# First u product by column halves, the second from split operands; an earlier Gram correction; the last output product in two parts

## The diff under test

At the start the banks of the first u are taken in the order k = 0, 2, 1, 3. The even ones (first 512 columns) stay f32 matmuls; the odd ones (last 512 columns) are made in three passes from split parts. For that ScalarE copies Wu's high part first and then the high parts of ctx's last 512 columns, GpSimd subtracts their low parts, and VectorE makes Wu's low part ahead of the statistics of x. ScalarE's whole-row copies of the first ctx, wanted only for their row sums, now go to `zT_hi` and `zT_lo`. VectorE corrects the first Gram matrix between the two splits of the second batch's ctx. At the end the last bank's product is made as two parts of 256 columns in two banks, each with an add and a store of its own.

```diff
@@ scalar
+            def first_c_high(t):
+                act.wait_ge(c_in[1], 16)
+                act.activation(c_hi[:, t, HALF:D], c_sb[0][:, t, HALF:D], ACT.Copy).then_inc(first_hi_s, 1)
...
             act.activation(Wu_first[:, :, :], z_ps[0][:, :].rearrange("p (t c) -> p t c", t=T), ACT.Copy).then_inc(wu_s, 1)
+            act.wait_ge(wu_s, 1)
+            act.activation(Wu_hi[:, :, :], Wu_first[:, :, :], ACT.Copy).then_inc(wu_hi_s, 1)
+            for t in range(T):
+                first_c_high(t)
             c_high(0, 0)
             c_high(1, 0)
             act.wait_ge(norms_in, 16)
             act.activation(tg[:, :], norms_sb[:, 0:2], ACT.Tanh).then_inc(tanh_done, 1)
-            act.wait_ge(wu_s, 1)
-            act.activation(Wu_hi[:, :, :], Wu_first[:, :, :], ACT.Copy).then_inc(wu_hi_s, 1)
@@ gpsimd
+            for t in range(T):
+                pool.wait_ge(first_hi_s, t + 1)
+                pool.tensor_tensor(c_lo[:, t, HALF:D], c_sb[0][:, t, HALF:D], c_hi[:, t, HALF:D].bitcast(f32),
+                                   ALU.subtract).then_inc(first_lo_s, 1)
             x_root(0)
@@ vector
+            dve.wait_ge(wu_hi_s, 1)
+            dve.tensor_tensor(Wu_lo[:, :, :], Wu_first[:, :, :], Wu_hi[:, :, :].bitcast(f32),
+                              ALU.subtract).then_inc(wu_lo_s, 1)
             x_stats(0)
...
-            dve.wait_ge(wu_hi_s, 1)
-            dve.tensor_tensor(Wu_lo[:, :, :], Wu_first[:, :, :], Wu_hi[:, :, :].bitcast(f32),
-                              ALU.subtract).then_inc(wu_lo_s, 1)
             u_statistics(0)
-            for t in range(T):
-                dve.wait_ge(c_hi_s, per_tile(1, t))
-                dve.tensor_tensor(c_lo[:, t, :], c_sb[1][:, t, :], c_hi[:, t, :].bitcast(f32),
-                                  ALU.subtract).then_inc(c_lo_s, 1)
+            second_c_low(0)
             gram_fix(0)
             group_deviation(0)
+            second_c_low(1)
...
-            for k in range(1, USES):
+            for k in range(1, USES - 1):
                 add_out(k, NB - 1)
+            for i in range(2):
+                last_add(i)
@@ tensor
-                for k in range(USES):
+                for k in first_uses():
...
                     for c in range(T):
-                        last = pe.matmul(w_ps[k][:, :], Wu_first[:, c, t * P:(t + 1) * P], c_sb[0][:, c, cols],
-                                         start=(c == 0), stop=(c == T - 1))
+                        if k % NH == 0:
+                            last = pe.matmul(w_ps[k][:, :], Wu_first[:, c, rows], c_sb[0][:, c, cols],
+                                             start=(c == 0), stop=(c == T - 1))
+                            continue
+                        if k == 1:
+                            pe.wait_ge(first_lo_s, c + 1)
+                        for w, v in ((Wu_hi, c_hi), (Wu_hi, c_lo), (Wu_lo, c_hi)):
+                            last = pe.matmul(w_ps[k][:, :], w[:, c, rows], v[:, c, cols],
+                                             start=(c == 0 and w is Wu_hi and v is c_hi),
+                                             stop=(c == T - 1 and w is Wu_lo))
                     last.then_inc(u_done, 1)
...
+            def last_out():
+                for i in range(2):
+                    bank = (z_ps[0], w_ps[USES - 1])[i][:, i * HALF // 2:(i + 1) * HALF // 2]
+                    for j in range(KN):
+                        row = slice(j * P, j * P + P)
+                        for z, w in ((zT_hi, B_hi), (zT_hi, B_lo), (zT_lo, B_hi)):
+                            last = pe.matmul(bank, z[:, T - 1, row], w[:, j, last_columns(i)],
+                                             start=(j == 0 and z is zT_hi and w is B_hi),
+                                             stop=(j == KN - 1 and z is zT_lo))
+                    last.then_inc(out_done, 1)
...
-            out_product(3, last_n)
+            last_out()
```

More of the change, by code:

```diff
@@ L167, in flamingo_block @@
         out_done, out_added = sem("out_done"), sem("out_added")
+        first_hi_s, first_lo_s, first_sums = sem("first_hi_s"), sem("first_lo_s"), sem("first_sums")
         kappa0_done, w_half = sem("kappa0_done"), sem("w_half")
@@ L193, in use, with last_columns @@
             return t, slice(h * HALF, (h + 1) * HALF)
+        def last_columns(i):
+            return slice(D - HALF + i * HALF // 2, D - HALF + (i + 1) * HALF // 2)
         def u_tiles(n):
@@ L201, in u_uses, with first_uses @@
             return [NH * t + h for t in u_tiles(n) for h in range(NH)]
+        def first_uses():
+            return [NH * t + h for h in range(NH) for t in range(T)]
         def u_tile(n, t):
@@ L338, in _ @@
                 t, cols = use(k)
+                if k == USES - 1:
+                    break
                 sp.wait_ge(out_added, per_use(NB - 1, k))
                 sp.dma_start(out[NB - 1, t][:, cols], uw[(NB - 1) % 2][:, t, cols]).then_inc(stored[t], 16)
+            for i in range(2):
+                sp.wait_ge(out_added, per_use(NB - 1, USES - 1) + i)
+                sp.dma_start(out[NB - 1, T - 1][:, last_columns(i)],
+                             uw[(NB - 1) % 2][:, T - 1, last_columns(i)]).then_inc(stored[T - 1], 16)
             for t in range(T):
-                sp.wait_ge(stored[t], 16 * (NB - 1 + NH))
+                sp.wait_ge(stored[t], 16 * (NB - 1 + NH + t))
         @block.gpsimd
@@ L489, in c_high @@
                 if n == 1:
-                    act.wait_ge(c_hi_s, per_tile(0, t))
+                    act.wait_ge(u_done, per_use(0, USES - 1))
+                    act.wait_ge(first_lo_s, t + 1)
                     act.wait_ge(cb_done, 1)
@@ L498, in c_high @@
                     act.wait_ge(c_in[n % 2 * T + t], 16 * (n // 2 + 1))
-                act.activation(c_hi[:, t, :], c_sb[n % 2][:, t, :], ACT.Copy,
+                high = c_hi[:, t, :] if n > 0 else (zT_hi, zT_lo)[t][:, :, :].rearrange("p t n -> p (t n)")
+                act.activation(high, c_sb[n % 2][:, t, :], ACT.Copy,
                                accum_out=c_sum[:, t:t + 1]).then_inc(c_hi_s, 1)
+            def first_c_high(t):
+                act.wait_ge(c_in[1], 16)
+                act.activation(c_hi[:, t, HALF:D], c_sb[0][:, t, HALF:D], ACT.Copy).then_inc(first_hi_s, 1)
             def cb_copy(n):
@@ L773, in u_statistics @@
                         k = NH * t + h
-                        dve.wait_ge(u_done, u_use(n, k))
+                        dve.wait_ge(u_done, per_use(0, first_uses().index(k)) if n == 0 else u_use(n, k))
                         step(dve.bn_stats(u_st[:, t, 6 * h:6 * h + 6], w_ps[k][:, :]))
@@ L915, in add_out, with last_add, second_c_low @@
                                          ALU.mult, ALU.add).then_inc(out_added, 1)
+            def last_add(i):
+                at = slice(i * HALF // 2, (i + 1) * HALF // 2)
+                dve.wait_ge(out_done, per_use(NB - 1, USES - 1) + i)
+                rows = uw[(NB - 1) % 2][:, T - 1, last_columns(i)]
+                dve.scalar_tensor_tensor(rows, (z_ps[0], w_ps[USES - 1])[i][:, at], tg2[:, 0:1], rows,
+                                         ALU.mult, ALU.add).then_inc(out_added, 1)
+            def second_c_low(t):
+                dve.wait_ge(c_hi_s, per_tile(1, t))
+                dve.wait_ge(u_done, per_use(0, USES - 1))
+                dve.wait_ge(first_lo_s, t + 1)
+                dve.tensor_tensor(c_lo[:, t, :], c_sb[1][:, t, :], c_hi[:, t, :].bitcast(f32),
+                                  ALU.subtract).then_inc(c_lo_s, 1)
             step(dve.memset(group_mean[:, :], 0.0))
@@ L1104, in first_u @@
                 pe.wait_ge(wu_s, 1)
-                for k in range(USES):
+                for k in first_uses():
                     t, cols = use(k)
-                    if t == 0:
-                        pe.wait_ge(c_in[k], 16)
-                    for c in range(T):
-                        last = pe.matmul(w_ps[k][:, :], Wu_first[:, c, t * P:(t + 1) * P], c_sb[0][:, c, cols],
-                                         start=(c == 0), stop=(c == T - 1))
+                    rows = slice(t * P, t * P + P)
+                    if k == 0:
+                        pe.wait_ge(c_in[0], 16)
+                    if k == 1:
+                        pe.wait_ge(wu_lo_s, 1)
+                    for c in range(T):
+                        if k % NH == 0:
+                            last = pe.matmul(w_ps[k][:, :], Wu_first[:, c, rows], c_sb[0][:, c, cols],
+                                             start=(c == 0), stop=(c == T - 1))
+                            continue
+                        if k == 1:
+                            pe.wait_ge(first_lo_s, c + 1)
[3 more added lines that the diff above has]
+                                             stop=(c == T - 1 and w is Wu_lo))
                     last.then_inc(u_done, 1)
```

## The computation

```python
# attention, per batch; x is normed by rows, ctx is not
t = Wt @ ctx;  p = Wp @ norm(x);  g = Wg @ ctx          # 256 x 1024
att = sum over a group of 32 rows of (p * g)            # one number per group
y   = Wz_group @ (att * t)                              # group norm over y
x   = x + tanh(g_xattn) * (groupnorm(y) * gn_w + gn_b + ctx)
# feed-forward, per row
z     = norm(x) @ A.T                                   # 512 = 64 experts x 8
gate  = softmax of the 16 largest of 64 router scores
x     = x + tanh(g_ffn) * 2 * ((z * gate) @ B.T)
```

## Where the time went without the edit

| | before |
|---|---|
| median of three runs | 327.59 us |
| the profiled execution's own time | 325.48 us |
| its span | 323.7 us |
| TensorE busy | 317.5 us (98%) |
| VectorE busy | 245.7 us (76%) |
| ScalarE busy | 173.6 us (54%) |
| GpSimd busy | 165.9 us (51%) |
| one ScalarE copy to a high part, 128x512 (L548) | 598 ns |
| one GpSimd subtraction to a low part, 128x512 (L388) | 1293 ns |

### Profiler output for the unedited kernel

One profiled execution on the slowest core, in us unless ns is written; L12 is line 12 of the kernel. 1 busy time (PEld: TensorE's weight loads), 2 busy tenths in 40 slices (PEclk: granted clock), 3 DMA queues, 4 the chain that ended last, 5 costly groups with the idle time before them and its releaser, 6 DMA issues.

```text
span 323.7 us, 5501 instructions
## 1 busy us (share of the span) xinstructions
PE 317.5 (98%) x1944; PEld 287.3 (89%) x1944; DVE 245.7 (76%) x635; ACT 173.6 (54%) x296; POOL 165.9 (51%) x156
## 2 busy tenths in 40 slices
PE   7999999999999999999999999999999999999995
PEld 6588998899988999898999899898999889989984
DVE  0777897595588836888987798887987798789362
ACT  2579845676256485286536648176555654354110
POOL 0174699199464969239581668429591580010000
PEclk9999999999999999999999999999999999999999
DMA  7999900980640595149951899228962632181102
GB/s 242 410 389 395 373 4 15 335 300 1 206 186 14 183 308 186 59 132 269 398 214 32 274 345 352 69 99 264 365 249 65 226 134 88 44 256 71 65 32 97
DMA packets 27946, 62.68 MB, mean 194 GB/s; under 512 B 2432, under 2 KB 12288, under 8 KB 27920
## 3 DMA queue, kind: packets, MB, share of 16 engines
q1 hardware_dynamic: 27568, 62.14, 54.4%
q10 hardware_dynamic: 352, 0.20, 0.2%
HBM read 46.34 MB, written 15.99 MB: 193 GB/s over the span
## 4 chain that ended last, share of the span: by engine, by line
PE 91%; DMA 4%; DVE 1%; SPq 1%; ACT 1%; issue 1%; ACTq 0%; DVEq 0%
PE z_ps L1213 20%; PE w_ps L1243 18%; PE w_ps L1132 12%; PE w_ps L1213 12%; PE z_ps L1083 9%; PE w_ps L1250 9%; DMA c_sb<-in_ctx 4%; PE t_ps L1160 2%; PE z_ps L1062 2%; PE w_ps L1083 2%; PE t_ps L1190 2%; DVE c_lo L936 1%; PE t_ps L1227 1%; PE z_ps L1160 1%; PE z_ps L1145 1%
## 5 line engine op out<-in xcount | busy, mean ns | idle before, releaser
L1243 PE MATMUL w_ps<-B_hi,zT_hi 128*128 128x512 f32 x128 | 50.8, 397 | 0.0
L1243 PE MATMUL w_ps<-B_lo,zT_hi 128*128 128x512 f32 x128 | 50.0, 391 | 0.0
L369 POOL TENSOR_TENSOR xT_lo<-xT_in,xT_hi 128x512 fp32r<-128x512 f32 x24 | 30.6, 1297 | 20.4 <-ACT xT_hi L481 17.6
L403 POOL TENSOR_TENSOR c_sb<-c_sb,x_sb 128x512 f32<-128x512 f32 x28 | 36.2, 1326 | 7.2 <-ACT c_sb L577 7.2
L388 POOL TENSOR_TENSOR c_lo<-c_sb,c_hi 128x512 fp32r<-128x512 f32 x24 | 30.3, 1293 | 14.3 <-DVE uw L835 14.3
L531 ACT ACTIVATE uw<-w_ps,neg_u 128x512 f32<-128x512 f32 x32 | 20.1, 684 | 28.8 <-DVE neg_u L780 28.8
L1213 PE MATMUL z_ps<-A_hi,hT_hi 128*128 128x288 f32 x160 | 34.6, 298 | 0.2 <-ACT hT_hi L548 0.2
L1250 PE MATMUL w_ps<-B_hi,zT_lo 128*128 128x512 f32 x128 | 34.3, 390 | 0.0
L1213 PE MATMUL z_ps<-A_lo,hT_hi 128*128 128x288 f32 x160 | 34.0, 294 | 0.0
L548 ACT ACTIVATE hT_hi<-t_ps 128x512 fp32r<-128x512 f32 x32 | 18.5, 598 | 28.8 <-DVE t_ps L856 22.4
L369 POOL TENSOR_TENSOR cT_lo<-cT_in,cT_hi 128x512 fp32r<-128x512 f32 x24 | 30.6, 1299 | 2.4 <-DVE uw L835 2.4
(11 more groups left out here) (165 smaller groups left out, 843.0 us busy)
## 6 DMA issues: line engine op xcount, KB each, us to landing
c_sb<-in_ctx SPq DMA_DIRECT2D x16, 512.0 KB, 7.6
x_sb<-in_x SPq DMA_DIRECT2D x16, 512.0 KB, 7.8
xT_in<-in_xT SPq DMA_DIRECT2D x14, 512.0 KB, 6.9
cT_in<-in_cT SPq DMA_DIRECT2D x14, 512.0 KB, 8.0
out_block<-uw SPq DMA_DIRECT2D x14, 512.0 KB, 5.6
w_through<-uw SPq DMA_DIRECT2D x10, 512.0 KB, 3.2
c_sb<-w_through SPq DMA_DIRECT2D x10, 512.0 KB, 4.2
z_through<-zg_sb SPq DMA_DIRECT2D x9, 256.0 KB, 2.3
```

The source lines that it names most:

```text
L369: last = pool.tensor_tensor(lo[:, chunks, :], came[:, chunks, :], hi[:, chunks, :].bitcast(f32), ALU.subtract)
L403: last = pool.tensor_tensor(c_sb[n % 2][:, t, cols], c_sb[n % 2][:, t, cols], x_sb[:, t, cols], ALU.add)
L1243: pe.matmul(w_ps[k][:, :], zT_hi[:, t, row], w[:, j, cols], start=(j == 0 and w is B_hi), stop=False)
```

## Forecast, written ahead of the run

TensorE was taken to bound the kernel: 0.4 us from the first u product, 0.96 from the idle before M and 0.3 to 0.5 at the end, about 1.7 us off 327.6, gave 325.9 us, range 324.0 to 327.7.

## On the chip

The kernel needs nearly the same time, 0.48% less.

The changed kernel takes 324.67 us (median of 11 runs, 324.14 to 326.03), the kernel before 326.33 us (11 runs); the ratio is 0.9952, 95% interval 0.9933 to 0.9971: 0.5% faster, 1.7 us between the two medians.

The account below looks back on a forecast made before the run.

Parts of the forecast that it names:

- What bounds the kernel: Whole kernel: TensorE, busy 98% of the span; gains only where it idles, does less, or behind its last matmul.
- TensorE's wait for the Gram correction: Before the product with Wp: 0.96 us idle goes once the correction runs with only one c_lo split ahead.
- The moved split: VectorE's second c_lo split, now behind the correction: ends by about 24.3 us, before the next batch's u at 25.2.
- The shorter first u product: At the start: split passes save up to 0.8 us, about 0.4 lost waiting; Gram matrix ends near 21.2 us.
- 0.4 us of stall on GpSimd's low parts: First u product: second low part ready about 11.7 us, TensorE wants it near 11.2; about 0.4 us of gain goes.
- The parted end: At the end: last add about 0.45 us instead of 0.75, store half as large; 0.3 to 0.5 us gained.
- The same time: Last product: twice as many matmuls at half the width take no longer.
- The sum: Whole kernel: about 1.7 us off 327.6, so 325.9 us.
- The range: Whole kernel: 324.0 to 327.7 us; chance of faster by over 1% 0.17, within 1% 0.78, slower 0.05.
- strongest way to the other side: Near 9 to 12 us: GpSimd and VectorE slow each other, low parts 2 us late; about 328.3 us; slower: 0.05.

Follow-up runs that it names:

- the first four kernels: Changed kernel with one edit each: Gram correction late again, 326.62 us; last product in one, 325.16; first u all f32, 325.02; router product spread, 327.47.

## Looking back

### Why the prediction was right in its sum, and where a term of it was wrong

**The main cause of the outcome is the moved Gram correction.** With that edit alone, on the kernel before, the median was 324.76 us against 326.24 of the kernel before beside it, ratio 0.9959 (0.9935 to 0.9983); the whole change has 0.9952 (0.9933 to 0.9971). With the correction put back behind both splits and the rest of the change kept, the ratio was 0.9981 (0.9957 to 1.0006).

**What bounds the kernel.** It was said that TensorE bounds it and only its idle time, its own work or the tail can give anything. This held. From the start of the product with Wp to the end of the last matmul the profiled executions took 295.8 us before (24.57 to 320.36, mean clock 1.000) and 296.1 with the correction alone moved (23.48 to 319.58, mean clock 0.998): what is won at 23 us is still there at the end, but for 0.3 us.

**TensorE's wait for the Gram correction, said to be worth 0.96 us.** This was right. In the kernel before, VectorE split both row tiles of the second ctx ahead of the correction, until 23.09 us; TensorE was ready at 23.61 and started at 24.57. With one split ahead the product starts with no idle time before it. In runs at full clock the edit alone brought 1.0 us (325.75 to 324.73). The moved split was forecast to end by 24.3; it took 1.22 us and ended at 22.9, far ahead of its use.

**The shorter first u product, said to be worth 0.4 us. This is the step that failed.** The prediction had the product end near 13.8 us and the first Gram matrix near 21.2, and so they stood in the changed kernel's trace (13.6 and 21.2, before 14.2 and 21.6). But the sum took it that the next stage may follow at once. With f32 put back and the rest kept, the kernel took 325.02 us, in runs at full clock 324.43 against 324.52 of the changed one: the term is nothing that can be measured. The second half of the first Gram matrix needs the transposed ctx, and TensorE waits 0.2 to 0.3 us for that DMA in four of the five traces with the shorter u product (in the fifth, router passes stood between and that half came later anyway), and not at all in the three with the f32 product; in those seven it starts between 15.8 and 16.2 us. The forecast took a product's end for the start of the next and did not look up when its operand lands. The other size in this term, 0.4 us of stall on GpSimd's low parts out of 0.8 us saved, has no one value: GpSimd was done at 11.16 us in the changed kernel's trace, and the product was 0.6 us shorter; it was done near 11.45 in two other traces with the split product, which was 0.25 us shorter there, and at 11.94 in a third, where ctx landed late and the product was 0.4 us longer than with f32. That the product ended near the forecast 13.8 us was thus partly luck.

**The parted end, said to be worth 0.3 to 0.5 us.** This was right. With the last product in one part and the rest of the change kept, the kernel took 325.16 us, in runs at full clock 0.4 us more than the changed one. The last add takes 0.48 us instead of 0.75, and from its end to the end of the span, with a store half as large, are 2.3 us instead of 2.5. "The same time" for the matmuls was off by 0.15 us: 24 passes of 256 columns take 2.88 us, 12 of 512 took 2.73.

**What the sum did not have: TensorE's clock.** By its mean over the run, the granted clock fell in 35 of 58 runs of the kernel before, and in 15 of 47 of the four kernels with the moved correction and the router product in its place. By the medians of each kernel such a run is 1.1 to 1.8 us longer than one at full clock (six runs of the kernel before, about 3 us longer, left out). The kernel before was never profiled in such a run; in the three traces that hold a fall, those of the changed kernel, of the kernel with the correction late again and of that with the wait filled, the clock goes to 0.50, the 1.2 GHz level, near 24 us and back to 1.00 between 27 and 28. What TensorE did before the fall: a router product of 16 passes of 64 columns over 16 rows, 2.0 us, and, where the correction came late, an empty wait behind it (0.96 us in the kernel before).

Three comparisons bear on this. On the chip of the first four kernels the clock fell in 33 of 47 runs with the empty wait (the kernel before, and the changed one with the correction late again) and in 10 of 24 without it. On the other chip it fell in 11 of 23 runs with the wait, and in 5 of 24 where the wait was taken away by the moved correction or filled with matmuls of no use. And with the router product spread between the Gram matmuls it fell in none of 12, though 1.1 us of wait stood behind them. So without the lump of small passes the clock never fell, and on both chips it fell more often where a wait stood behind the lump. The counts are small and the chips differ, so the rates aren't well known, and why some runs fall and others don't, with the same instructions, stays open.

So the edit gains twice: 1.0 us by the wait, and, as an estimate, 0.4 us in the mean over runs, since a loss of about 1.5 us became rarer by about 28 in 100.

**The sum was met by luck.** In runs at full clock the whole change is worth 1.2 us (about 325.7 to 324.52), not 1.7. The other 0.5 us of the measured 1.7 (326.33 to 324.67) come from the clock: the median of the kernel before lies 0.6 us above its runs at full clock (326.33 to 325.7), that of the changed kernel 0.15 us (324.67 to 324.52). A gain that nobody had counted stood in for the u product's 0.4 us, which did not come.

The Trainium skill ("TensorE: Matmul & The Clock Gate", Part 1) says that "the default state is throttled, and activity releases the throttle", with 1.2 and 2.4 GHz as the two states. The traces agree on the two levels: the granted clock reads 1.00 and 0.50 there, and the product with Wp takes 2.99 us where the clock fell during it and 1.92 to 1.97 us at full clock.

**The range and the strongest way to the other side.** The forecast of 325.9 us stood on 327.6 us for the kernel before, the median of three runs 3.2 us apart. With 11 runs that median is 326.33, so the measured 324.67 lies 1.2 us under the forecast, though the difference, 1.7 us, was met. The spread of those three runs (325.56, 327.59, 328.80) fits the falling clock: the runs of the kernel before at full clock lie around 325.7, those at 0.993 to 0.995 around 327, those at 0.990 at 328.4 to 329.3. The prediction's strongest way to a slower kernel was that GpSimd and VectorE slow each other on their splits near 9 to 12 us. In the changed kernel's trace the two never met there: VectorE's split of Wu was done at 8.4 us, before GpSimd's began at 8.6, and GpSimd's two early splits took 2.52 us in all beside VectorE's statistics.

### What to carry to other kernels

When TensorE bounds a kernel, look for the one wait in its order that another engine's fixed order of work causes, and move the operation it waits for ahead of work that has time; that one reordering was worth 1.0 of the 1.2 us that all the edits gave at full clock. A product made shorter gains only as far as the operands of the next one have landed, so read their landing before counting it. Where a kernel's time has two levels, list each run's granted clock: a short wait behind a stretch of small matmuls cost about 1.0 us by itself here and, by estimate, another 0.4 us in the mean by the clock.

### What the runs showed of the hardware

- TensorE's clock fell with TensorE never idle: in the changed kernel it was busy in every window from 20 to 30 us and still granted 0.50 from 24.0 to 27.0, 0.8 us behind the end of 2.0 us of passes with 16 rows and 64 columns.
- Small passes between large ones cost more than in a lump: 16 router passes and 32 Gram passes took 11.4 us interleaved (14.55 to 25.94), and 9.2 us one behind the other in the kernel with only the correction moved (14.27 to 23.48, two small passes of another product among them).
- A subtraction of 128x1024 on VectorE took 2.02 us (the first row tile of ctx) while GpSimd added 128x512 pieces, and 1.22 us (the second row tile) after GpSimd had stopped at 21.4 us. With the correction late again, the second row tile's took 2.29 us (20.39 to 22.68), beside GpSimd until 21.6. The Trainium skill ("GPSIMD Engine Reference", section 1, Specifications) says that GpSimd shares its SBUF interfaces with VectorE, with contention for VectorE instructions that have two SBUF inputs; this one has two, and the trace agrees. The correction moved between the two splits thus also put the second split behind GpSimd's work.
